# Scores of attention 1 in groups of four instead of two, with one bank less for projections and outputs

**Profiler page.** How to read it: one execution, slowest core, us unless ns; L and a number is a source line. 1 busy time by engine, 2 the same in 40 slices (tenths; PEclk the granted TensorE clock), 3 DMA queues, 4 the chain that set the end, 5 groups by cost and what they waited for, 6 DMA issues and landing times.

```text
span 925.5 us, 18224 instructions
## 1 busy us (share of the span) xinstructions
PE 862.7 (93%) x6223; PEld 729.9 (79%) x6223; DVE 588.8 (64%) x1924; ACT 448.4 (48%) x1139; POOL 306.7 (33%) x376
## 2 busy tenths in 40 slices
PE   6999889999998978999999999879999999998798
PEld 5766668865564767999999999768989898998597
DVE  3777766566869675665666565855665565655564
ACT  3366642246766433545454545334454545454331
POOL 8266611136656332221222122241233223222210
PEclk9999989999999988999999999989999999999799
DMA  9400000010100001011201110301201120110001
GB/s 271 116 1 2 2 1 1 1 58 2 36 1 2 1 8 51 24 35 57 59 23 35 58 58 28 123 22 35 59 24 36 58 58 24 35 24 1 1 1 46
DMA packets 33577, 34.19 MB, mean 37 GB/s; under 512 B 3286, under 2 KB 32641, under 8 KB 33489
## 3 DMA queue, kind: packets, MB, share of 16 engines
q1 hardware_dynamic: 32144, 31.60, 11.1%
q0 software_dynamic: 1344, 1.44, 0.7%
HBM read 31.97 MB, written 1.05 MB: 36 GB/s over the span
## 4 chain that ended last, share of the span: by engine, by line
PE 65%; DVE 10%; issue 3%; POOL 2%; ACT 2%; DVEq 0%; ACTq 0%; POOLq 0%
PE bank L297 13%; PE bank L298 13%; PE bank L299 13%; PE bank L1433 6%; PE bank L1414 5%; DVE E L903 3%; PE bank L1420 3%; PE bank L1330 3%; PE bank L1340 2%; PE bank L1354 1%; DVE stats L928 1%; PE bank L1462 1%; PE bank L1464 1%; PE bank L1463 1%; PE bank L1310 1%
## 5 line engine op out<-in xcount | busy, mean ns | idle before, releaser
L732 POOL TENSOR_TENSOR E<-E,rs 128x256 f32<-128x256 f32 x128 | 79.0, 617 | 354.8 <-DVE rs L1154 354.8
L840 ACT ACTIVATE E<-bank,nm 128x129 f32<-128x129 f32 x256 | 92.1, 365 | 86.8 <-DVE nm L1148 85.9
L684 POOL TENSOR_TENSOR E<-E,nm 128x512 f32<-128x512 f32 x96 | 98.5, 1048 | 78.3 <-DVE nm L903 78.3
L741 ACT ACTIVATE PT<-bank 128x256 f32<-128x256 f32 (+1 forms) x130 | 50.3, 387 | 127.9 <-PE bank L1420 126.2
L903 DVE CUSTOM_DVE_ANT_0 E<-bank,mask 128x128 f32<-128x128 f32 x384 | 84.6, 285 | 16.7 <-PE bank L1330 16.7
L1154 DVE RECIPROCAL rs<-sum 128x2 f32<-128x2 f32 x128 | 21.2, 166 | 110.2 <-ACT E L840 110.1
L1433 PE MATMUL bank<-PT,v 128*128 128x128 f32 x512 | 81.3, 283 | 4.2 <-DVE v L1140 1.9
L1433 PEld LDWEIGHTS bank<-PT,v 128*128 128x128 f32 x512 | 74.4, 197 | 11.9 <-ACT PT L741 4.8
L1414 PE MATMUL bank<-kT,qT 128*128 128x129 f32 x512 | 78.5, 276 | 1.6 <-ACT qT L831 1.6
L297 PE MATMUL bank<-w_v,cT 128*128 128x256 f32 x256 | 77.6, 303 | 2.5 <-issue 1.6
L804 ACT ACTIVATE E<-E 128x512 f32<-128x512 f32 x96 | 59.3, 629 | 39.1 <-POOL E L684 39.1
(11 more groups left out here) (275 smaller groups left out, 2373.2 us busy)
## 6 DMA issues: line engine op xcount, KB each, us to landing
wst_q<-in_L_xattn_wq_dram SPq DMA_DIRECT2D x16, 256.0 KB, 2.8
wst_k<-in_L_xattn_wk_dram SPq DMA_DIRECT2D x16, 256.0 KB, 3.5
wst_v<-in_L_xattn_wv_dram SPq DMA_DIRECT2D x16, 256.0 KB, 3.6
wo_st<-in_L_xattn_wo_dram SPq DMA_DIRECT2D x16, 256.0 KB, 3.8
v_row<-in_L_xattn_bv_dram SPq DMA_DIRECT2D x16, 128.0 KB, 3.5
bias_v_row<-in_L_xattn_bias_v_dram SPq DMA_DIRECT2D x16, 128.0 KB, 4.2
oz<-in_ctx_dram SPq DMA_DIRECT2D x2, 512.0 KB, 9.4
x_all<-in_x_dram SPq DMA_DIRECT2D x2, 512.0 KB, 11.4
```

What stands on the lines that cost most here:

```text
L684: nc.gpsimd.tensor_tensor(E[:, t % SLOTS], E[:, t % SLOTS], nm[:, t % SLOTS, :, None].broadcast_to([P, 4, P]), ALU.subtract).then_inc(S["s ...
L732: nc.gpsimd.tensor_tensor(e, e, rs3[:, G % EXPS, 0:nb, None].broadcast_to([P, nb, P]), ALU.mult).then_inc(N["P_ready"], 1)
L840: last = nc.scalar.activation(E3[:, G % EXPS, b, :], Sb[G % 2][:, b * T3:(b + 1) * T3], ACT.Exp, scale=SCALE3, bias=nm3[:, G % EXPS, b:b + ...
```

**Old kernel.**

- Time, median of 3 runs: 926.34 us (925.72 to 927.07)
- Profiled execution, its own time and its span: 927.27 us, 925.5 us
- Busy: TensorE, VectorE, ScalarE, GpSimd: 862.7, 588.8, 448.4, 306.7 us
- Granted TensorE clock, mean: 0.976
- First scores of attention 1 (TensorE): 51.67 us
- Last output turned back (L1360, step U): 133.72 us
- First MLP matmul behind attention 1: 138.24 us
- Projections of the second half behind the first scores: `k1`, `k1`, `v1`, and the turn `p0`: 1.68, 1.64, 1.66, 0.66 us

**Reference program.**

```python
x = layer_norm(hidden_states, ln1_w, ln1_b)
q = (x @ q_w + q_b).reshape(B, LQ, H, HD).transpose(0, 2, 1, 3)          # H = 16, HD = 16
k = (encoder_hidden_states @ k_w + k_b).reshape(B, LK, H, HD).transpose(0, 2, 1, 3)
v = (encoder_hidden_states @ v_w + v_b).reshape(B, LK, H, HD).transpose(0, 2, 1, 3)
scores = jnp.where(mask, jnp.einsum('bhqd,bhkd->bhqk', q, k) * scale, mask_value)
attn = jax.nn.softmax(scores, axis=-1)
out = jnp.einsum('bhqk,bhkd->bhqd', attn, v).transpose(0, 2, 1, 3).reshape(B, LQ, D)
hidden = out @ cproj_w + cproj_b + residual
```

**Patch.**

`S` of an even step now writes the scores of four 32-row groups, for two batches, into four banks: the two score banks, the second output bank and the second projection bank. `S` of the odd step that follows has no TensorE part; VectorE still does its reading at that place. The heads of a pair of steps are assigned differently (`place_of`), so that an even and an odd step are the two row pairs of the same two batches. While scores use them, all projections share `Ab[0]` and all outputs `Ob[0]`. The list of attention 1 is new (`quad_order`): `k1`, `p0` and `v1` of the second half stand ahead of the first scores, and more of the keys and values of attention 2 at its end. VectorE copies two more of the transposes (steps 3 and 5).

```diff
+FIRST_QUAD = {1: 0}
...
+def quad_order(layer, early, late):
+    M = HALVES * half_pairs(layer)
+    order = []
+    for i in range(M // 2 + 2):
+        if FIRST_QUAD[layer] <= i < M // 2:
+            order.append(("S", layer, 2 * i))
...
+        if 1 <= i <= M // 2:
+            order.append(("X", layer, 2 * i - 1))
+        order += early.get(i, [])
+        if 1 <= i <= M // 2:
+            order.append(("T", layer, 2 * i - 2))
+        if i >= 2:
+            order.append(("PV", layer, 2 * i - 3))
+        if FIRST_QUAD[layer] <= i < M // 2:
+            order.append(("S", layer, 2 * i + 1))
+        if i >= 2:
+            order.append(("O", layer, i - 2))
+        if 1 <= i <= M // 2:
+            order += [("T", layer, 2 * i - 1), ("PV", layer, 2 * i - 2)]
+        if i >= 2:
+            order.append(("U", layer, i - 2))
+        if i < M // 2:
+            order.append(("X", layer, 2 * i))
+        order += late.get(i, [])
+    return order
...
-ATTEND1 = attention_order(1, {
-    0: [("k1", 1, 0)], 1: [("p0", 1, 0), ("k1", 1, 1)], 2: [("pv0", 1, 0), ("m1", 1, 0)], 3: [("pv0", 1, 1), ("m1", 1, 1), ("n1", 1, 0)],
-    4: [("v1", 1, 1)], 5: two("y1", 1), 6: two("z1", 1), 7: two("q1", 1), 8: [("bias", 0, 0)], 9: [("w", 0, 2)], 10: [("w", 0, 3), ("bias", 1, 0)],
-    11: [("cols", 0, 1), ("cols", 0, 2)], 13: two("ctx1", 0), 14: [("o1", 0, 0), ("m2", 0, 0)], 15: [("o1", 0, 1), ("m2", 0, 1), ("n2", 0, 0)],
-    16: [("k2", 0, 0)], 17: two("y2", 0) + [("k2", 0, 1)], 18: two("z2", 0) + [("v2", 0, 0), ("bias", 0, 1)], 19: [("k2", 1, 0), ("k2", 1, 1)],
-    20: [("v2", 1, 0)]})
+ATTEND1 = [("k1", 1, 0), ("p0", 1, 0), ("k1", 1, 1), ("v1", 1, 1)] + quad_order(
+    1, {0: [("pv0", 1, 0), ("m1", 1, 0)], 2: two("z1", 1), 3: [("q1", 1, 0)], 4: [("q1", 1, 1)], 5: [("cols", 0, 1), ("cols", 0, 2)], 6: two("ctx1", 0),
+        7: [("o1", 0, 0)], 8: [("o1", 0, 1)]},
+    {0: [("pv0", 1, 1), ("m1", 1, 1), ("n1", 1, 0)], 1: two("y1", 1), 3: [("bias", 0, 0)], 4: [("w", 0, 2)], 5: [("w", 0, 3), ("bias", 1, 0)], 7: [("m2", 0, 0)],
+     8: [("m2", 0, 1), ("n2", 0, 0), ("k2", 0, 0)], 9: [("k2", 0, 1), *two("y2", 0), ("k2", 1, 0), *two("z2", 0), ("v2", 0, 0), ("bias", 0, 1), ("k2", 1, 1), ("v2", 1, 0)]})
...
-COPIED_ON_DVE = {1: (7, 9, 11), 2: range(1, 21, 2)}
+COPIED_ON_DVE = {1: (3, 5, 7, 9, 11), 2: range(1, 21, 2)}
...
+WINDOWS = {layer: range(PLACE["S", layer, 2 * first], PLACE["S", layer, HALVES * half_pairs(layer) - 1]) for layer, first in FIRST_QUAD.items()}
...
+    A_BANK.append(0 if n == 0 or any(PLACE[step] in window for window in WINDOWS.values()) else 1 - A_BANK[-1])
...
+    alone = step[0] == "PV" and step[1] in WINDOWS or step[0] == "pv0" and 1 in WINDOWS and PLACE[step] >= WINDOWS[1][0]
+    O_BANK.append(0 if alone else step[2] if step[0] == "mlp" else n % 2)
...
         def A_free(pe, n):
-            if n >= 2:
-                A_read(pe, n - 1)
+            if A_PAST[n] is not None:
+                A_read(pe, A_PAST[n] + 1)
+            if n in NEXT_A:
+                pe.wait_ge(S["S_read"], LAYERS[NEXT_A[n]]["done"] + 2 * HALVES * half_pairs(NEXT_A[n]))
...
+        def score_bank(layer, t):
+            return (Sb[0], Sb[1], Ob[1], Ab[1])[t % 4] if in_quad(layer, t // 2) else Sb[t % 2]
+        def place_of(L, m):
+            kt, rest = divmod(m, 2 * L["per"])
+            b, second = divmod(rest, 2)
+            return 2 * kt + second, b
...
                     elif what == "S":
+                        if in_quad(h, i) and i % 2:
+                            continue
...
                             pe.wait_ge(S["S_read"], L["done"] + 2 * i)
+                        if in_quad(h, i) and i == 2 * FIRST_QUAD[h]:
+                            A_read(pe, LAST_A[h] + 1)
+                            O_read(pe, LAST_O[h] + 1)
...
-                            for e in range(2):
+                            for e in range(4 if in_quad(h, i) else 2):
                                 at = (2 * R + e) % 4 * 32
-                                last = pe.matmul(Sb[e][:, n * width:(n + 1) * width], qT[half][at:at + 32, kt, batch * P:(batch + 1) * P],
+                                last = pe.matmul(score_bank(h, 2 * i + e)[:, n * width:(n + 1) * width], qT[half][at:at + 32, kt, batch * P:(batch + 1) * P],
                                                  L["k"][half][at:at + 32, kt, :, batch * P:(batch + 1) * P], start=True, stop=True)
```

More of the change, by code:

```diff
@@ L28 @@
 VW = 32
-TWO_BANKS = 2
+FIRST_QUAD = {1: 0}
 H3 = 16
@@ L78, in attention_order @@
     return order
+def quad_order(layer, early, late):
[4 more added lines that the diff above has]
+            order.append(("S", layer, 2 * i))
+        elif i < FIRST_QUAD[layer]:
+            order += [("S", layer, 2 * i), ("S", layer, 2 * i + 1)]
+        if 1 <= i <= M // 2:
[17 more added lines that the diff above has]
+    return order
 def mlp_order(h, between):
@@ L280 @@
 A_FILLS = fills(A_READERS)
+WINDOWS = {layer: range(PLACE["S", layer, 2 * first], PLACE["S", layer, HALVES * half_pairs(layer) - 1]) for layer, first in FIRST_QUAD.items()}
+A_BANK, O_BANK, A_PAST, O_PAST = [], [], {}, {}
+for n, (step, _) in enumerate(A_FILLS):
+    A_BANK.append(0 if n == 0 or any(PLACE[step] in window for window in WINDOWS.values()) else 1 - A_BANK[-1])
+    A_PAST[n] = max((m for m in range(n) if A_BANK[m] == A_BANK[n]), default=None)
+for n, (step, _) in enumerate(O_FILLS):
+    alone = step[0] == "PV" and step[1] in WINDOWS or step[0] == "pv0" and 1 in WINDOWS and PLACE[step] >= WINDOWS[1][0]
+    O_BANK.append(0 if alone else step[2] if step[0] == "mlp" else n % 2)
+    O_PAST[n] = max((m for m in range(n) if O_BANK[m] == O_BANK[n]), default=None)
+LAST_A, NEXT_A, LAST_O = {}, {}, {}
+for layer, window in WINDOWS.items():
+    LAST_A[layer] = max(n for n, (step, _) in enumerate(A_FILLS) if A_BANK[n] == 1 and PLACE[step] < window[0])
+    NEXT_A[min(n for n, (step, _) in enumerate(A_FILLS) if A_BANK[n] == 1 and PLACE[step] > window[-1])] = layer
+    LAST_O[layer] = max(n for n, (step, _) in enumerate(O_FILLS) if O_BANK[n] == 1 and (step[0] == "pv0" if layer == 1 else step[0] == "mlp" or step[1] == 1))
 T_AT, A_AT, O_AT = ({fill[0]: n for n, fill in enumerate(table)} for table in (T_FILLS, A_FILLS, O_FILLS))
@@ L466, in A_free, with O_read, in_quad @@
         def A_free(pe, n):
-            if n >= 2:
-                A_read(pe, n - 1)
-        def O_free(pe, n):
[L473 to L476, removed]
+            if A_PAST[n] is not None:
+                A_read(pe, A_PAST[n] + 1)
+            if n in NEXT_A:
+                pe.wait_ge(S["S_read"], LAYERS[NEXT_A[n]]["done"] + 2 * HALVES * half_pairs(NEXT_A[n]))
+        def O_read(pe, n):
+            for s, e in (("O_act", "A"), ("O_dve", "V")):
+                if read_by(O_FILLS, n, e):
+                    pe.wait_ge(S[s], read_by(O_FILLS, n, e))
+        def O_free(pe, n):
+            if O_PAST[n] is not None:
+                O_read(pe, O_PAST[n] + 1)
+        def in_quad(layer, i):
+            return layer in FIRST_QUAD and i >= 2 * FIRST_QUAD[layer]
+        def score_bank(layer, t):
[4 more added lines that the diff above has]
+            return 2 * kt + second, b
         def places(L, m, e):
-            R, b = divmod(m, L["per"])
+            R, b = place_of(L, m)
             r = 2 * R + e
@@ L486, in places @@
                     at = j if L["own"] == 4 else 2 * bb + j
-                    row, column = (j, b % 2 * 2 + e) if L["own"] == 4 else (2 * e + j, batch)
+                    row, column = (j, R % 2 * 2 + e) if L["own"] == 4 else (2 * e + j, 2 * bb + R % 2)
                     vh = r if L["own"] == 4 else 2 * r + j
@@ L761, in _ @@
                         n = A_AT[step]
-                        bank = Ab[n % 2]
+                        bank = Ab[A_BANK[n]]
                         act.wait_ge(S["A_full"], n + 1)
@@ L813, in _ @@
                             act.wait_ge(S["g_low"], HALVES * MT)
-                        copy(sums[:, i % 2], Ob[n % 2][:, :]).then_inc(S["O_act"], 1)
+                        copy(sums[:, i % 2], Ob[O_BANK[n]][:, :]).then_inc(S["O_act"], 1)
                     elif what == "h3":
@@ L830, in _ @@
                             act.wait_ge(N["S_full"], GROUP_AT[h - 1, (i[0], 2 * i[1] + 1)] + 1)
-                        nc.scalar.activation(qT3[:, i[0], i[1] * TOK:(i[1] + 1) * TOK], Ab[n % 2][:, :], ACT.Identity, bias=const(0, h, i[0])
+                        nc.scalar.activation(qT3[:, i[0], i[1] * TOK:(i[1] + 1) * TOK], Ab[A_BANK[n]][:, :], ACT.Identity, bias=const(0, h, i[0])
                                              ).then_inc(S["A_act"], 1)
@@ L867, in _ @@
                             act.wait_ge(N["g_low"], i - 1)
-                        nc.scalar.activation(g4[:, i % 2], Ab[n % 2][:, :], ACT.Gelu, bias=col("L3_xattn_b_fc1", i % MT)).then_inc(S["A_act"], 1)
```

(51 more changed lines are left out.)

**Effect.** The kernel needs nearly the same time, 0.31% more.

The changed kernel takes 930.09 us (median of 20, 926.64 to 932.45) against 926.58 us for the kernel before, timed beside it. The ratio is 1.0031 with a 95% interval of 1.0018 to 1.0044: slower by 0.31%, about 2.9 us (the medians are 3.5 us apart; the ratio stands near that of the means). The profiled execution took 928.41 us, its span is 926.6 us.

A forecast was written before the change was run, and what follows sets the result against it. TensorE was taken to bound the stretch, narrowly: 7 to 8 us saved by quads, less 2 to 3 us at the start and about 1 us for single banks, leaves about 4: 926.3 - 4.3 = 922.0 us, range 917.0 to 928.0.

The forecast's parts named there:

- four row groups would run at once: Score steps of attention 1: four row groups overlap, sixteen records in roughly 1.1 to 1.25 us instead of 2.12.
- eight quads save 7 to 8 us of TensorE: Scores of attention 1: eight groups of four take 7 to 8 us off TensorE, not all of it collected.
- The loss at the start: First scores of attention 1: moved projections start score work later and TensorE loses filler, 2 to 3 us taken off.
- The loss from single banks: Attention 1: single-bank projections and outputs wait for their readers, about 1 us taken off the saving.
- The step that failed outright: First scores to end of attention 1: TensorE busy over nine tenths, except where VectorE is fuller, 88 to 99 us.
- The strongest way to the other side: First three quads: VectorE limits, TensorE idles 6 us more and at single banks; about 929 us; slower overall given 0.23.

**Why the prediction was wrong.**

The main cause of the measured outcome: two places of the new list of steps, one at the start and one at the end of attention 1, cost more than the scores in groups of four (quads) bring. With both put right the kernel took 921.36 us (ratio to the kernel before 0.9933, 0.9907 to 0.9959), 9.1 us less than with the change as it is. Differences between kernels are taken from such ratios, to runs of the kernel before on the same chip, and not from the plain times.

- That four row groups would run at once, sixteen records in 1.1 to 1.25 us, was right: 1.08 us. On this the Trainium skill, page "TensorEngine Tiling (Array Packing)", section "Performance Considerations", adds that reading the result banks may become the bottleneck once TensorE is that much faster. The trace agrees for the first quads: sixteen mask reads at 0.21 us are 3.4 us for each, and the third quad waits 1.08 us for them; from the fourth on no quad waits.
- That eight quads save 7 to 8 us of TensorE was right. By the rows it is 8.3 us (16 x 1.06 us before, 8 x 1.08 us after); in the kernel with both places put right TensorE is busy 8.1 us less than before.
- The loss at the start, where the second half's projections were moved ahead of the first scores and no longer fill the waits between them, was put at 2 to 3 us. It was seen but too small: from the first scores or the moved projections to the query projection of the second half, 27.89 us in either kernel, TensorE sits idle 1.56 us before and 7.44 us after, 5.9 us more. With the second half's projections of keys and values and their transposes put back between the first scores, and nothing else moved, the kernel fell to 927.71 us (0.9994), 3.4 us less. With both places put right 3.1 us more idle time than before the change is left in the whole stretch. It is not the mask reads: TensorE waits 2.5 us in all for them there, and waited 3.2 us before. The transposes of the scores wait 3.1 us, in three places, for something that the profile doesn't show, and not at all before; what it is stays open.
- The loss from single banks, one for all projections and one for all outputs, was put at 1 us. At the start alone two waits for a bank are 0.94 and 1.76 us. With quads and single banks under the old list of steps the kernel took 935.6 us, 7.4 us more than before. How much of that is the banks was not separated, so what they cost stays open.
- The step that failed outright was what the sum left out: the end of attention 1. The prediction took TensorE to be busy for over nine tenths of the time to the end of attention 1, but for one place in its middle, and gave the end no term. In the kernel before, the end reads otherwise, 12.09 of 15.63 us at a granted clock of 0.86:

```profile
122.61:138.24 15.63, 12.09 (x74) 10.42 (x73) 9.18 (x17) 5.90 (x8) 2.50 (x2) 0.86 0.00 1
```

The end waits for other engines, then, and the prediction did not follow VectorE through its list there. The scaling `y2` of the norm, which the MLP's input needs, had moved behind the second key projection of attention 2. VectorE reached it at 128.04 us instead of 121.52 us (5.3 us later, counted from the first product of the stretch, which itself came 1.26 us later in that execution), TensorE waited 2.12 us, and then worked at 1.2 GHz from 131.7 to about 145.4 us. With `y2` alone moved ahead of that projection the kernel took 925.02 us (0.9971), 5.6 us less than with the change as it is. By the traces most of that is the clock: the stretch to the MLP is 4.6 us shorter, of which 3.9 us are busy time for the same matmuls and 0.75 us idle time.
The strongest way to the other side that was named, VectorE as the limit of the first three quads with 6 us more of idle time there, gave 929 us, close to the 930.09 us measured. The 6 us were seen (5.9 us). But alone they don't pay back the 8.3 us; that they were paid back came from the end, which this way doesn't name, so the nearness of its time is in part luck.

Open: the granted clock of the end was read from one trace of each kernel, and it differs between them: from 120 to 145 us 0.74 in the changed kernel and 0.66 with only the keys put back, both with the wait of 2.12 us; 0.86 with `y2` alone moved and 0.93 with both, without it; 0.86 before the change. The kernel with the new list and groups of two, which has the wait 8 us later, had 0.80 from 128 to 153 us. That the wait brings the clock down is what these six traces suggest; no run changed the clock alone. VectorE also copies two more of the transposes in the changed kernel (0.69 us each); this was not tested apart, but no quad waits behind these copies.

**What to carry to other kernels.**

Where every engine walks one list in order, a step that only one engine needs still has a place on that engine: when a list is rewritten, follow the step that the next stage waits for (here the norm's scaling) through the engine that does it, and ask what now stands ahead of it and what that waits for. Concurrency bought with spare banks changes which list is good; try the new resource and the new list apart and together, since here each alone was 7 to 10 us slower than the kernel before and the two together, with two groups of steps moved, 6 us faster. Work that looks free to pull ahead may be the filler of the very wait that the change makes longer.

**What the hardware showed that was not expected.**

The second pair of row groups cost almost nothing: sixteen records of 256 columns in 1.08 us, eight in 1.06 us. Sixteen in one stream would be 3.63 us, an estimate by the query projection's pace of 0.45 us for 512 columns, so the four groups ran about 3.4 times as fast. The Trainium skill, page "TensorE: Matmul & The Clock Gate", section "Why this matters for your kernels", gives 3.07 times for four groups with 512 columns; this estimate, with 256 float32 columns, is a little above it.

In the changed kernel TensorE fell to 1.2 GHz at 131.7 us behind waits that were each short: 1.55, 0.40 and 2.12 us between 120.8 and 128.6 us, with matmuls in between, and it was at work again when the clock fell. With the last of them gone the granted clock from 120 to 145 us rose from 0.74 to 0.86. The kernel before fell too, at about 127.1 us, and came back at 130.4 us. The price is large beside the waits: the same matmuls of the stretch took 3.9 us more of TensorE's time at the lower mean clock (0.95 against 0.99 over the stretch).
